# Sigmoids of a pair layer by Tanh, and row maxima of the second half of a block in two other banks

### What does this kernel compute?

```python
def _block(...):
    ...
    attn = jnp.einsum('bthd,bshd->bhts', q, k) * scale
    attn = jax.nn.softmax(attn, axis=-1)
    out = jnp.einsum('bhts,bshd->bthd', attn, v)
    ...

def _L1_attn_ref(inputs, tW, tb, cW, cb, aW, ab, frW, frb, ffW, ffb):
    x = inputs
    for i in range(2):
        t = jax.nn.relu(x @ tW[i] + tb[i])
        c = jax.nn.sigmoid(x @ cW[i] + cb[i])
        x = t * c + x * (1.0 - c)
    ...  # A: relu of pairwise scores of x
    att = jnp.einsum('bij,bjd->bid', jax.nn.softmax(A, axis=-1), x)
    concat = jnp.concatenate([inputs, att], axis=-1)
    z = jax.nn.sigmoid(concat @ ffW + ffb)
    r = jax.nn.sigmoid(concat @ frW + frb)
    return r * inputs + z * z
```

### What does the change do?

The 16 row maxima get the bank list MAXBANK: the last five use banks 2 and 3. The steps of the first score tiles stand between them (`scores`), and `as_rows(0)` comes after the tenth tile of maxima instead of the eleventh; the steps of `as_rows(1)`, the value products and the masked low halves move accordingly. In the pair layer, sigmoid(y) becomes (1 + tanh(y/2))/2, with Tanh read straight from the bank with the halved bias, in a table set that also holds Exp; the clamp, Ln and the second Exp drop out, and the square of z is taken on ScalarE. An Exp is now taken from either table set, whichever is loaded. ORDER is new for the tensor, scalar and vector engines.

```diff
@@ -88,40 +87,39 @@
-ROWS0 = NMAX // 2 + 2
+MAXBANK = [1, 2, 0, 1, 2, 0, 1, 2, 0, 1, 2, 3, 2, 3, 2, 3]
...
@@ -137,7 +135,7 @@
 def build(nc, iters, patches, weights, experts, consts, out):
     f32, f16 = mybir.dt.float32, mybir.dt.float16
     ALU, ACT, AX = mybir.AluOpType, mybir.ActivationFunctionType, mybir.AxisListType
-    LNEXP = "natural_log_exp_and_others"
+    SETS = {"lnexp": "natural_log_exp_and_others", "tanh": "exp_and_others"}
...
@@ -450,10 +448,12 @@
 
             def functions(name):
 
+                if name == "exp":
+                    name = "tanh" if loaded_set[0] == "tanh" else "lnexp"
                 if loaded_set[0] != name:
                     loaded_set[0] = name
-                    if name == "lnexp":
-                        A.preload_act_table_set(LNEXP)
+                    if name in SETS:
+                        A.preload_act_table_set(SETS[name])
                     else:
                         A.preload_act_table(name)
 
@@ -490,26 +490,6 @@
                         functions("lnexp")
                         wait(norm_mm, f"var{o}")
                         yield from rsqrt(k, bank(x, 1), 1e-5)
-
-                    def sigmoids(n, parts):
-
-                        functions("lnexp")
-                        wait(clamped, n)
-                        for y in parts:
-                            last = A.activation(y, y, ACT.Exp, scale=-1.0)
-                        last.then_inc(sigmoid_act.of[x], 1)
-                        yield
-                        functions("lnexp")
-                        wait(sigmoid_act, f"exp{n}")
-                        for k, y in enumerate(parts):
-                            last = A.activation(lnv[x][:, k], y, ACT.Ln, scale=FAR, bias=FAR)
-                        last.then_inc(sigmoid_act.of[x], 1)
-                        yield
-                        functions("lnexp")
-                        wait(sigmoid_act, f"ln{n}")
-                        for k in range(len(parts)):
-                            last = A.activation(rs[x][:, k], lnv[x][:, k], ACT.Exp, scale=-1.0, bias=math.log(FAR))
-                        last.then_inc(sigmoid_act.of[x], 1)
 
                     yield
                     square_x(0)
@@ -556,21 +536,21 @@
                             wait(rows_mm, 2 * l + g)
                             A.copy(ql[x][HR:HR + GH, g].rearrange("p i t -> p (i t)"),
                                    bank(x, 3, IT, rows=GH, row0=HR)).then_inc(rows_ready.of[x], 1)
-                            for s in (range(2) if g == 0 else range(2, len(STEPS))):
+                            for k in (range(7) if g == 0 else range(7, 16)):
+                                s, cc = k // 2, k % 2
+                                m = TC[cc][1]
                                 yield
-                                for cc, (_, m) in enumerate(TC):
-                                    yield
-                                    functions("lnexp")
-                                    wait(score_mm, 16 * l + 2 * s + cc)
-                                    A.activation(pt[x][s // 2 % 2][0:m, cc, 2 * (s % 2):2 * (s % 2) + 2].rearrange("p a t -> p (a t)"),
-                                                 bank(x, cc, 2 * T, rows=m), ACT.Exp).then_inc(exp_ready.of[x], 1)
+                                functions("exp")
+                                wait(score_mm, 16 * l + k)
+                                A.activation(pt[x][s // 2 % 2][0:m, cc, 2 * (s % 2):2 * (s % 2) + 2].rearrange("p a t -> p (a t)"),
+                                             bank(x, cc, 2 * T, rows=m), ACT.Exp).then_inc(exp_ready.of[x], 1)
 
                         def inverse_sums(g):
                             functions("lnexp")
                             wait(sums_ready, 2 * l + g)
                             A.activation(lnv[x][:, g, 0:IT], lnv[x][:, g, 0:IT], ACT.Ln).then_inc(lsum_ready.of[x], 1)
                             yield
-                            functions("lnexp")
+                            functions("exp")
                             wait(lsum_ready, 2 * l + g)
                             A.activation(rs[x][:, g, 0:IT], lnv[x][:, g, 0:IT], ACT.Exp,
                                          scale=-1.0).then_inc(rsum_ready.of[x], 1)
@@ -652,9 +632,10 @@
                         if i:
 
                             wait(pair_dve, "mixed0")
-                        A.activation(tS[x], bank(x, 2 - 2 * i), ACT.Relu, bias=w("tb", i, i + 1))
-                        yield
-                        yield from sigmoids(i, [cS[x]])
+                        A.activation(tS[x], bank(x, 2 - 2 * i), ACT.Relu, bias=w("tb", i, i + 1)).then_inc(sigmoid_act.of[x], 1)
+                        yield
+                        functions("tanh")
+                        A.activation(cS[x], bank(x, 3 - 2 * i), ACT.Tanh, scale=0.5, bias=w("cb", i, i + 1)).then_inc(sigmoid_act.of[x], 1)
                     yield
                     wait(pair_mm, "tokens")
                     for cc, (_, m) in enumerate(LC):
@@ -680,7 +661,13 @@
                     wait(pair_mm, "attend")
                     A.copy(att[x], bank(x, 3)).then_inc(pair_act.of[x], 1)
                     yield
-                    yield from sigmoids(2, [tS[x], cS[x]])
+                    functions("tanh")
+                    wait(pair_mm, "gates")
+                    A.activation(cS[x], bank(x, 0), ACT.Tanh, scale=0.5, bias=w("frb")).then_inc(sigmoid_act.of[x], 1)
+                    A.activation(tS[x], bank(x, 2), ACT.Tanh, scale=0.5, bias=w("ffb")).then_inc(sigmoid_act.of[x], 1)
+                    yield
+                    wait(sigmoid_act, "force")
+                    A.activation(tS[x], tS[x], ACT.Square, scale=0.5, bias=0.5).then_inc(sigmoid_act.of[x], 1)
 
                     yield
                     centred(4)
@@ -711,6 +698,8 @@
             last.then_inc(filled, 1)
 
             dve.wait_ge(first_loaded, 16)
+            for name, n in (("cb", 2), ("frb", 2)):
+                V.tensor_scalar(w(name, 0, n), w(name, 0, n), 0.5, None, ALU.mult)
...
@@ -813,12 +801,13 @@
                                                    ALU.mult, ALU.add).then_inc(k1_ready.of[x], 1)
                         for n in range(NMAX):
                             yield
-                            maximum(l, n, (n + 1) % 3)
-                            if n == ROWS0 + 3:
+                            maximum(l, n, MAXBANK[n])
+                            if n in (9, 10):
                                 yield
-                                masked_low(l, 0)
-                        yield
-                        masked_low(l, 1)
+                                masked_low(l, 0, n - 9)
+                        for hp in range(2):
+                            yield
+                            masked_low(l, 1, hp)
 
@@ -984,33 +973,19 @@
                     wait(bias_added)
                     V.scalar_tensor_tensor(Xf, ysum[x], SC ** -2, Xf, ALU.mult, ALU.add).then_inc(x_ready.of[x], 1)
 
-                    def clamp(parts):
-
-                        for y, src, bias in parts:
-                            last = V.tensor_scalar(y, src, bias, -87.0, ALU.add, ALU.max)
-                        last.then_inc(clamped.of[x], 1)
-
                     yield
                     scale_z(9, zf)
                     for i in range(2):
                         yield
 
                         src = zf if i == 0 else xh[x][:, 0].rearrange("p i t -> p (i t)")
-                        wait(pair_mm, f"mix{i}")
-                        clamp([(cS[x], bank(x, 3 - 2 * i), w("cb", i, i + 1))])
-                        yield
-                        wait(sigmoid_act, f"exp{i}")
-                        V.tensor_tensor(dS[x], src, tS[x], ALU.subtract).then_inc(own.of[x], 1)
-                        yield
-
-                        wait(sigmoid_act, f"inv{i}")
-
-                        wait(own, seen[0])
-                        seen[0] += 1
-                        V.scalar_tensor_tensor(cS[x], cS[x], 1.0, rs[x][:, 0], ALU.add, ALU.mult)
-                        then(V.tensor_tensor(dS[x], dS[x], rs[x][:, 0], ALU.mult))
-                        then(V.scalar_tensor_tensor(dS[x], cS[x], 2.0, dS[x], ALU.subtract, ALU.mult))
-                        V.tensor_tensor(xh[x][:, i].rearrange("p i t -> p (i t)"), dS[x], src, ALU.add).then_inc(pair_dve.of[x], 1)
+                        wait(sigmoid_act, f"relu{i}")
+                        then(V.tensor_tensor(dS[x], src, tS[x], ALU.subtract))
+                        yield
+                        wait(sigmoid_act, f"mix{i}")
+                        then(V.scalar_tensor_tensor(dS[x], cS[x], 1.0, dS[x], ALU.add, ALU.mult))
+                        V.scalar_tensor_tensor(xh[x][:, i].rearrange("p i t -> p (i t)"), dS[x], -0.5, src,
+                                               ALU.mult, ALU.add).then_inc(pair_dve.of[x], 1)
                     yield
                     wait(pair_dve, "mixed1")
```

(104 more changed lines are left out.)

### What does the profiler show before the change?

How to read it: one execution, slowest core, us unless ns; L and a number is a source line. 1 busy time by engine, 2 the same in 40 slices (tenths; PEclk the granted TensorE clock), 3 DMA queues, 4 the chain that set the end, 5 groups by cost and what they waited for, 6 DMA issues and landing times.

```text
span 591.4 us, 7506 instructions; the slowest of 8 cores (583.7 to 591.4 us)
## 1 busy us (share of the span) xinstructions
PE 524.5 (89%) x2900; PEld 291.7 (49%) x2900; DVE 341.0 (58%) x825; ACT 316.3 (53%) x637; POOL 17.8 (3%) x23
## 2 busy tenths in 40 slices
PE   7879988898879999998769899988979999996876
PEld 3444444444446555654434455444535555563642
DVE  3596269834446374755784597447355455545753
ACT  1488786977534303424656678867764413214452
POOL 0080000000000000000000000000000000000000
PEclk9799999999979999999897999999999999998579
DMA  8920002200050000000000000000000000000000
GB/s 227 331 82 1 1 0 65 79 1 1 0 164 0 1 1 1 1 1 0 14 2 1 14 1 2 2 0 0 1 1 0 1 2 0 2 1 0 1 1 27
DMA packets 4067, 15.23 MB, mean 26 GB/s; under 512 B 448, under 2 KB 1600, under 8 KB 3392
## 3 DMA queue, kind: packets, MB, share of 16 engines
q1 hardware_dynamic: 4032, 14.76, 8.3%
HBM read 13.94 MB, written 0.81 MB: 25 GB/s over the span
## 4 chain that ended last, share of the span: by engine, by line
PE 64%; DVE 17%; ACT 14%; DMA 2%; issue 1%; SPq 1%
PE ps L1112 17%; PE ps L1355 11%; PE ps L1402 11%; DVE nm L770 5%; PE ps L1232 3%; PE ps L1165 3%; PE ps L1122 3%; PE ps L1234 3%; DMA img<-patches 2%; ACT regC L565 2%; PE ps L1269 1%; ACT lnv L473 1%; PE ps L1146 1%; ACT rs L477 1%; PE ps L1250 1%
## 5 line engine op out<-in xcount | busy, mean ns | idle before, releaser
L1112 PE MATMUL ps<-z,W 128*128 128x394 f32 (+2 forms) x224 | 86.1, 517 | 3.8 <-DVE z L754 3.0
L1355 PE MATMUL ps<-regA,W1s 128*128 128x396 f16 x384 | 70.5, 330 | 0.0
L770 DVE TENSOR_REDUCE nm<-ps 128x2 f16<-128x394 f32 (+1 forms) x128 | 64.7, 556 | 8.1 <-PE ps L1146 7.9
L1402 PE MATMUL ps<-regC,W2s 128*128 128x396 f16 x384 | 67.0, 330 | 0.0
L1112 PEld LDWEIGHTS ps<-z,W 128*128 128x128 f32 (+1 forms) x224 | 40.3, 192 | 35.8 <-issue 6.5
L1232 PE MATMUL ps<-regA,k 128*69 128x394 f16 (+1 forms) x128 | 44.9, 351 | 9.0 <-DVE nm L770 4.4
L1355 PEld LDWEIGHTS ps<-regA,W1s 128*128 128x128 f16 x384 | 37.0, 98 | 31.9 <-issue 5.7
L1402 PEld LDWEIGHTS ps<-regC,W2s 128*128 128x128 f16 x384 | 37.1, 97 | 28.6 <-issue 1.9
L1112 PE MATMUL ps<-sq,C 128*128 128x394 f32 (+1 forms) x80 | 36.6, 542 | 8.8 <-ACT sq L482 6.5
L1234 PE MATMUL ps<-regA,k 68*69 68x394 f16 (+1 forms) x128 | 44.2, 345 | 0.0
L1146 PE MATMUL ps<-k,regA 128*128 128x197 f16 (+1 forms) x256 | 36.7, 255 | 7.7 <-DVE nm L770 4.9
(11 more groups left out here) (214 smaller groups left out, 875.1 us busy)
## 6 DMA issues: line engine op xcount, KB each, us to landing
img<-patches SPq DMA_DIRECT2D x12, 392.0 KB, 7.0
img<-experts SPq DMA_DIRECT2D x4, 1024.0 KB, 9.4
W<-weights SPq DMA_DIRECT2D x1, 2862.5 KB, 21.1
W<-weights SPq DMA_DIRECT2D x1, 984.0 KB, 10.5
out<-regB SPq DMA_DIRECT2D x4, 198.0 KB, 2.7
W<-weights SPq DMA_DIRECT2D x3, 128.0 KB, 4.9
C<-consts SPq DMA_DIRECT2D x1, 261.0 KB, 8.2
C<-consts SPq DMA_DIRECT2D x1, 214.5 KB, 21.0
```

Of the source, the lines that this page charges most:

```text
L770: V.tensor_reduce(nm[x][0:m, i, cc, 2 * hp:2 * hp + 2], bank(x, b, 2 * T, rows=m).rearrange("p (a t) -> p a t", a=2), AX.X, ALU.max, negat ...
L1112: return mm(bank(x, b, n, rows=rows), lhsT, rhs, start=True, stop=True)
L1355: mm(bank(x, j), W1s[:, ws, o:o + P], xe[x][:, e, zp], start=(e == 0 and ws == 0 and zp == 0), stop=False)
L1402: last = mm(bank(x, (e + 1) % 4), W2s[:, ws, o:o + D], hs[x][:, j, hp], start=(j == 0 and ws == 0 and hp == 0), stop=(j == NJ - 1 and ws = ...
```

### How fast was the old version?

| what | value |
| --- | --- |
| median of 3 runs | 593.21 us (592.64 to 595.07) |
| profiled execution, its own time | 593.17 us |
| span of the profile (core 1) | 591.4 us; cores 583.7 to 591.4 |
| TensorE busy | 524.5 us (89%) |
| VectorE busy | 341.0 us (58%) |
| ScalarE busy | 316.3 us (53%) |
| chain that ended last | PE 64%, DVE 17%, ACT 14%, DMA 2%, issue 1%, SPq 1% |
| mean granted TensorE clock, core 1 | 0.956 |
| busy TensorE in 231 to 267 and in 490 to 528 us | 36.00 and 38.00 us |
| busy TensorE in 540 to 548, 548 to 568, 568 to 591.4 us | 4.45, 15.66, 17.44 us |
| an Exp or Ln over 128x396 in the pair layer | 527 or 528 ns |
| a two-input VectorE operation over 128x396 | 560 to 572 ns |

### What was expected?

TensorE was taken to bound the kernel, busy 524.5 of 591.4 us. Sum: 593.2 - 5.6 (gates) - 1 (clock) - 1 (last gates) - 3 (banks) + 2 (loads) = 584.6 us; turns perhaps 2 more; forecast 583 us, range 576 to 591.

### What happened to the run time?

The edit saved 3.2% of the run time.

The changed kernel takes 575.96 us against 594.09 us for the kernel before on the same chip, a ratio of 0.9683 (95% interval 0.9633 to 0.9733), some 18 us less. The profiled execution after took 573.56 us, with a span of 571.8 us.

A forecast was written before the change was run, and what follows sets the result against it.

The forecast's parts named there:

- The gates shorten two uncovered waits: Last pair layer: each mix falls from 4.67 and 4.70 us to about 1.85, twice 2.8, gaining 5.6 us.
- 0 for the other pair layers: Other pair layers (231 to 267, 490 to 528 us): TensorE is busy without a gap, so 0 gain.
- 8 to 12 more table loads cost 2 us: ScalarE: Tanh and Ln tables differ; 10 to 15 us of loads, mostly under TensorE's work, charged at 2 us.
- 1 us comes back from TensorE's clock: Four products between the last pair layer's mixes, 3.02 us against 1.52 just before: about 1 us back from shorter idle time.
- The new banks bring 3 us: Attention blocks: maxima and exponentials go side by side within one stream, shortening TensorE's 4.9 + 4.4 us waits; gain 3 us.
- Turns fitted to the shorter work bring 2 us more: Order of the engines' steps: turns fitted to the shorter work may bring 2 us beyond the sum.
- The last gates beside the other stream's norm give 1 us: Last gates, standing beside the other stream's norm: gain 1 us.
- The counter-case, loads on the chain and 598 us: Maxima in banks 2 and 3 delay value products; ten loads on chain (12.8 us); 598 us; slower by over 0.5%: 0.07.

### Why the prediction had the right side and too small a gain

The measured outcome, 594.1 to 576.0 us, has as its main cause the order of the two streams' steps in the last stretch of the kernel, from the first stream's last pair layer on, written anew for gates that are shorter. With the Tanh gates in place everywhere, giving only this stretch the new order took 9.1 us off one kernel (595.3 to 586.2 us), and giving it the old order back put 12.9 us onto the changed one (576.0 to 588.8 us). The traces show where: the two streams' last layers, which used to begin 10 us apart, now begin 2.3 us apart, and of the 14.0 us by which the tail, the part behind the last expert product, is shorter (63.7 to 49.7 us), 11.3 lie behind the last mix (a mix is the step of the pair layer that blends x and its Relu by a gate). The second part comes with the new order and banks of the blocks: 10.2 us beside the 9.1, or 6.5 beside the 12.9, according to which is exchanged first. It is all in TensorE's busy time on the same 2,900 products, which can only be the clock. The gates are the condition and not the gain: alone, in the old order, the kernel took 595.3 us, 0.27% more than before.

- **The gates shorten two uncovered waits from 4.7 us to 1.85 and bring 5.6 us by themselves.** This is the step that failed. They bring nothing by themselves. In the old order the two waits took 4.6 and 2.5 us, in the changed kernel 4.2 and 2.5, which is 2.7 us and not 5.6. The sum left out three things. A bare mix is 2.5 us, since the Relu, which used to run beside VectorE's clamp, now stands in front of the Tanh on one engine (0.59 + 0.59 us). The first wait is not uncovered: TensorE was idle for only 5.3 of the 12.5 us from 535.5 to 548, and its fixed list holds ten products of the other stream in that wait, which shorter gates do not remove. And the old order put an Ln of the other stream in between, so that table loads stood on the chain, three of 1.28 us in the last 60 us, one of them between Relu and Tanh (543.44 us); the new order has one at this place too (530.65 us), beside VectorE's steps for the other stream. The sum also counted 0 for the other pair layers, from stretches that lie beside their ends: at the end of the first round (278.8 to 290.9 us) the same two waits stand on the chain, and with Tanh in the old order the time up to the last expert product grew from 527.7 to 534.0 us.
- **8 to 12 more table loads cost 2 us.** The count was right (35 instead of 25). Their cost stands in no run by itself, but fewer lie under TensorE's work than was assumed: the chain of waits of the whole execution holds 14 instead of 7, which is 9.0 us more. In the tail ScalarE makes three loads in either order with Tanh; with the old order all three are on the chain, with the new one a single one (553.09 us, 1.28 us in the changed kernel). The Trainium skill's page "ScalarE: Activation LUTs" says under "Rules for kernel authors" to group functions by table set and do all of one set before switching. The gain here did not come that way: the new order has as many switches in the tail and hides two of them. Under "What ACT_TABLE_LOAD costs" the same page of the Trainium skill gives about 1283 ns for the load, as measured here, and about 1380 ns of drain, 2.66 us in all; in this trace the next Ln starts 0.01 us behind the load (553.09 + 1.28, then 554.38), so here a load costs 1.28 us on the chain, and the measurement decides.
- **1 us comes back from TensorE's clock.** Far too small. Over the kernel the same 2,900 products took 14.9 us less (524.5 to 509.6 us), half of it in the tail (46.9 to 39.7 us). There the kernel before had 14 us at a granted clock of 0.56 behind its two waits, the changed one full clock from 538 us on. At the one place that the prediction named nothing came back on the profiled core: the four products between the two mixes take 3.02 us before and after. The Trainium skill's page "TensorE: Matmul & The Clock Gate", Part 1, says that the throttled state is the default and that activity releases it, which fits: the four products behind the first mix took 3.02 us, and 1.33 with extra products right ahead of them. That test gave no time back (596.2 us): its extra products took 9.9 us, the first batch of them behind the wait and not in it, while the kernel's own products took 6.5 us less. So no run shows what the clock alone is worth in time.
- **The new banks bring 3 us.** Not settled, and not by the mechanism that was named. TensorE's waits for row maxima in the scores fell from 9.3 to 3.6 us, as expected, but other waits took their place: ahead of the tail its idle time was 50.1 us before and 52.2 after. The new blocks in the old order took 652.2 us, and the old blocks in the new order 642.4 us, so blocks and order can't be priced apart. New blocks with their order outside the tail are together worth 6.5 us (595.3 to 588.8) to 10.2 us (586.2 to 576.0), in busy time and not in idle time. How much of that is the banks stays open.
- **Turns fitted to the shorter work bring 2 us more.** The mis-sized term: it was an afterthought of the sum and is the largest one, 9 to 13 us for the last stretch alone. With clamp, Exp, Ln and Exp in the new order the kernel took 625.4 us and its tail 76.6 us; with Tanh in that same order 49.7. So the same replacement is worth 27 us of tail in one order and 2.9 us (63.7 to 60.8) in the other.
- **The last gates beside the other stream's norm give 1 us.** No run shows this term by itself. What the runs show in its place is where the two last gates stand: in the kernel with Tanh in the old order they begin 14.8 us apart (551.80 and 566.60 us), in the changed kernel 5.4 us (545.84 and 551.19 us).
- **The counter-case, loads on the chain and 598 us,** had half of the mechanism right: with the gates in the old order loads did come onto the chain, 13 instead of 7 in all, and the kernel took 595.3 us. That the new banks hold up the value products is not what any run shows.

That the time came out on the forecast side owes something to luck: the gates' 5.6 us, the main term of the sum, were not there, and two terms put at 1 us (the clock) and 2 us (the turns) more than made up for it.

### What carries over to other kernels?

Where two streams share in-order engines, a shorter dependent chain is worth what the order of steps lets it be: price it with the order that it will run in, and look for steps of the other stream that stand between its parts, above all those with another table. When a clamp or a bias moves onto the engine that already holds a sibling step, add that step to the chain. Look also at how far apart the streams run the same layer at the end of the kernel, where nothing else is left to fill in: here 10 us against 2.3. And price a wait of TensorE together with the slow products behind it: here 14.9 us of the gain came as busy time of the same products and 4.7 us as idle time.

### What did the runs show of the hardware that was not expected?

The clock loss outlasts the idle time ahead of it: behind two waits of 4.7 us each, in which TensorE was idle for some 2.0 and 3.3 us, the products ran for 14 us at a mean granted clock of 0.56, although TensorE was busy for 12.7 of them. An activation can start 0.01 us behind a table load. And a list of instructions can differ from itself: the changed kernel and the one with the old order in the tail have the same list for TensorE up to a point that their profiled cores reach after 486.2 and 489.0 us, 2.8 us apart, with different stretches of low clock. (Their last expert products end at 522.1 and 527.9 us; the other 3 us are the order.) Where it isn't said otherwise, the lengths of the tails and the busy times above are those of one core in one execution; the times and ratios are not.
